# Experts' results added onto token rows in memory by scatters, with one normalisation before the routes

### Which function is being tuned?

```python
xn = layernorm(x)                                   # the caller's, no gamma
mu, var = mean(xn), mean((xn - mu) ** 2)
xn = (xn - mu) * rsqrt(var + 1e-5) * gamma + beta   # the block's own
logits = xn @ Wr + br                               # 8 experts
top_vals, top_idx = top_k(logits, 2)
w = softmax(top_vals)
y = sum over the two chosen e of  w_e * (gelu(xn @ W1[e] + b1[e]) @ W2[e] + b2[e])
x = x + y                                           # W1: 256 x 512, W2: 512 x 256
```

### What was edited?

`combine` and `slot_out` are gone. The rows in `slot_in` get two more columns (`SW = D + 2`): the token's number and the weight of this choice. Slots that no token takes hold the numbers of 128 spare rows. `dispatch` stages each row twice with the two columns, and SP stores each group of `rows_c` (residual plus biases) to a table `sums_dram` in memory. In `expert_rows`, DVE multiplies the tile's product by the weight column and copies the token numbers to an index buffer, and POOL, instead of the plain store, issues a scatter that adds the 128 rows onto `sums_dram` at those numbers. SP loads tile t only when `result(t-4)` is done, since the two columns are read there. At the end two transfers, on the queues of SP and ACT, copy `sums_dram` to `out` from memory to memory. The two normalisations become one, with the two reciprocal deviations worked out as one; the added epsilon moves from the root's bias into a DVE operation for all normalisations.

```diff
+SW = D + 2
...
-        self.slot_in = nc.dram_tensor("slot_in", [SLOT_TILES * P, D], F32, kind="Internal").ap()
-        self.slot_out = nc.dram_tensor("slot_out", [SLOT_TILES * P, D], F32, kind="Internal").ap()
+        self.slot_in = nc.dram_tensor("slot_in", [SLOT_TILES * P, SW], F32, kind="Internal").ap()
+        self.sums_dram = nc.dram_tensor("token_sums", [(NT + 1) * P, D], F32, kind="Internal").ap()
...
-                do(v.tensor_scalar(c.rstd[:, :], c.rstd[:, :], 1.0 / D, None, ALU.mult))
+                if normed_twice:
+                    do(v.tensor_scalar(c.rstd[:, :], c.rstd[:, :], 1.0 / D, None, ALU.mult))
+                    do(v.tensor_scalar(tmp, c.rstd[:, :], LN_EPS, LN_EPS * LN_EPS, ALU.mult, ALU.add))
+                    do(v.tensor_tensor(c.rstd[:, :], c.rstd[:, :], tmp, ALU.add))
+                else:
+                    do(v.tensor_scalar(c.rstd[:, :], c.rstd[:, :], 1.0 / D, LN_EPS, ALU.mult, ALU.add))
...
-                a.activation(c.rstd[:, :], c.rstd[:, :], ACT.Sqrt, bias=c.eps_col[:, 0:1]).then_inc(rooted, 1)
+                a.activation(c.rstd[:, :], c.rstd[:, :], ACT.Sqrt).then_inc(rooted, 1)
...
-                                 bc(zeros.unsqueeze(1), [P, SLOT_TILES, D])).then_inc(filled, 16)
+                                 bc(empty.unsqueeze(1), [P, SLOT_TILES, SW])).then_inc(filled, 16)
...
-                    v.memset(zeros, 0.0).then_inc(zeroed, 1)
+                    v.memset(empty, 0.0).then_inc(zeroed, 1)
+                    v.wait_ge(zeroed, 1)
+                    v.tensor_scalar(empty[:, D:D + 1], c.iota_p[:, 0:1], float(NT * P), None, ALU.add).then_inc(zeroed, 1)
...
-                    a.activation(rows[parity], c.rows_a[:, bass.ds(g * 2 * D, 2 * D)], ACT.Copy).then_inc(staged, 1)
+                    to = rows[parity].rearrange("p (t j d) -> p t j d", t=2, j=2)
+                    x = c.rows_a[:, bass.ds(g * 2 * D, 2 * D)].rearrange("p (t d) -> p t d", t=2)
+                    a.activation(to[:, :, :, 0:D], bc(x.unsqueeze(2), [P, 2, 2, D]), ACT.Copy).then_inc(staged, 1)
+                    a.activation(to[:, :, :, D], bc(ids[:, bass.ds(g * 2, 2)].unsqueeze(2), [P, 2, 2]),
+                                 ACT.Copy).then_inc(staged, 1)
+                    a.activation(to[:, :, :, D + 1], weights[:, bass.ds(g * 2, 2), :], ACT.Copy).then_inc(staged, 1)
...
+                pool.iota(ids, [[P, NT]], base=0, channel_multiplier=1,
+                          allow_small_or_imprecise_dtypes=True).then_inc(numbered, 1)
...
-                    pool.wait_ge(staged, g + 1)
+                    pool.wait_ge(staged, g * 3 + 3)
...
-                                                    rows[parity][0:n, u * D:(u + 1) * D], None).then_inc(landed[parity], 16)
+                                                    rows[parity][0:n, (u * 2 + j) * SW:(u * 2 + j + 1) * SW],
+                                                    None).then_inc(landed[parity], 16)
...
                     sp.sem_inc(sent, 1)
+                    sp.wait_ge(b_added, g + 3)
+                    sp.dma_start(c.sums_dram[bass.ds(g * 2 * P, 2 * P), :].rearrange("(t p) d -> p t d", p=P),
+                                 c.rows_c[:, bass.ds(g * 2 * D, 2 * D)].rearrange("p (t d) -> p t d", t=2)
+                                 ).then_inc(started, 16)
                 groups(sp, body)
                 sp.wait_ge(b1_loaded, 16)
+                sp.wait_ge(started, 16 * GROUPS2)
...
                     sp.wait_ge(turned, t + 1)
+                    sp.wait_ge(out_ready, t + 1)
                     sp.dma_start(x_in[:, u, :], c.slot_in[bass.ds(t * P, P), :]).then_inc(arrived[u], 16)
...
+                sp.wait_ge(out_free, S + 4)
+                sp.dma_start(out[0:N // 2, :].rearrange("(a b) d -> a (b d)", a=125),
+                             c.sums_dram[0:N // 2, :].rearrange("(a b) d -> a (b d)", a=125)).then_inc(written, 16)
+                sp.wait_ge(written, 32)
...
+                a.wait_ge(out_free, S + 4)
+                a.dma_start(out[N // 2:N, :].rearrange("(a b) d -> a (b d)", a=125),
+                            c.sums_dram[N // 2:N, :].rearrange("(a b) d -> a (b d)", a=125)).then_inc(written, 16)
+                a.wait_ge(written, 32)
...
-                    pe.wait_ge(out_ready, t + 1)
+                    pe.wait_ge(out_ready, t + 3)
...
-                for x, n in ((copied, 2), (biased, 2), (out_ready, 2)):
+                for x, n in ((copied, 2), (biased, 2), (out_ready, 4)):
...
-                    v.tensor_copy(y_out[:, slot, :], c.ps[:, (6 + u) * 512:(6 + u) * 512 + D]).then_inc(out_ready, 1)
+                    v.tensor_copy(token[:, slot:slot + 1], x_in[:, slot, D:D + 1]).then_inc(numbered, 1)
+                    v.tensor_scalar(y_out[:, slot, :], c.ps[:, (6 + u) * 512:(6 + u) * 512 + D],
+                                    x_in[:, slot, D + 1:D + 2], None, ALU.mult).then_inc(out_ready, 1)
...
-                    pool.wait_ge(out_ready, t + 3)
+                    pool.wait_ge(numbered, t + 1)
+                    pool.wait_ge(out_ready, t + 5)
                     pool.sem_inc(gate, 1)
-                    pool.dma_start(c.slot_out[bass.ds(t * P, P), :], y_out[:, slot, :]).then_inc(stored[slot], 16)
+                    pool.indirect_dma_start(c.sums_dram[:, :], bass.IndirectOffsetOnAxis(ap=token[:, slot:slot + 1], axis=0),
+                                            y_out[:, slot, :], None, compute_op=ALU.add).then_inc(stored[slot], 16)
                     pool.wait_ge(stored[slot], (t - slot) * 4 + 16)
                     pool.sem_inc(out_free, 1)
                 tiles(pool, 4, body)
-def combine(c, out):
...
-            layer_norm(c, c.rows_c, c.rows_a, "ln_x3")
-            layer_norm(c, c.rows_a, c.rows_a, "ln_tok", False, L1_ffn_gamma, L1_ffn_beta)
+            layer_norm(c, c.rows_c, c.rows_a, "ln_tok", False, L1_ffn_gamma, L1_ffn_beta, normed_twice=True)
...
-            expert_rows(c, b1_sb, L1_ffn_W2)
-            combine(c, out)
+            expert_rows(c, b1_sb, L1_ffn_W2, out)
```

More of the change, by code:

```diff
@@ L399, in tiles_of_ten, with layer_norm @@
             body(i * 10 + u)
-def layer_norm(c, src, dst, name, have_stats=False, gamma=None, beta=None, add_to=None):
+def layer_norm(c, src, dst, name, have_stats=False, gamma=None, beta=None, add_to=None,
+               normed_twice=False):
     nc = c.nc
@@ L2193, in dispatch @@
     nc = c.nc
-    rows = [c.scores[:, k * 512:(k + 1) * 512] for k in range(2)]
+    rows = [c.scores[:, 2048 + k * 4 * SW:2048 + (k + 1) * 4 * SW] for k in range(2)]
+    ids = c.scores[:, 0:NT]
+    weights = c.small[:, 0:2 * NT].rearrange("p (j t) -> p t j", j=2)
     b2_sb = c.scores[0:NE, 1024:1024 + D]
@@ L2208, in _ @@
             def _(a):
+                a.wait_ge(numbered, 1)
                 def body(g, parity, last):
@@ L2285, in _, with expert_rows @@
                 v.wait_ge(b_added, GROUPS2 + 2)
-def expert_rows(c, b1_sb, w2):
+def expert_rows(c, b1_sb, w2, out):
     nc = c.nc
@@ L2295, in expert_rows @@
     o = NE * K2 * D
-    x_in = c.rows_a[:, o:o + 4 * D].rearrange("p (b n) -> p b n", b=4)
-    x_t = c.rows_a[:, o + 1024:o + 1536].rearrange("p (b n) -> p b n", b=2)
-    y_out = c.rows_a[:, o + 1536:o + 2560].rearrange("p (b n) -> p b n", b=4)
+    x_in = c.rows_a[:, o:o + 4 * SW].rearrange("p (b n) -> p b n", b=4)
+    o += 4 * SW
+    x_t = c.rows_a[:, o:o + 512].rearrange("p (b n) -> p b n", b=2)
+    y_out = c.rows_a[:, o + 512:o + 1536].rearrange("p (b n) -> p b n", b=4)
     hid = c.scores[:, 0:1024].rearrange("p (b n) -> p b n", b=2)
@@ L2310, in expert_rows @@
         stored = [sem(f"stored{u}") for u in range(4)]
+        numbered, written = sem("numbered"), sem("written")
+        token = s.enter_context(nc.sbuf_tensor("exp_token", [P, 4], U32))
         def load_experts(eng, r):
@@ L2460, in _ @@
                 tiles(pool, 4, body)
-def combine(c, out):
-    nc = c.nc
-    RG = 8
-    ring = c.scores[:, 0:RG * D].rearrange("p (s d) -> p s d", d=D)
-    w0, w1 = c.small[:, 0:NT], c.small[:, NT:2 * NT]
-    with Semaphores(nc) as s:
-        def sem(n):
-            return s.sem(f"comb_{n}")
-        idx_ready, gate, added, written = sem("idx"), sem("gate"), sem("added"), sem("written")
-        landed = [sem(f"landed{u}") for u in range(RG)]
-        idx = s.enter_context(nc.sbuf_tensor("comb_idx_buf", [P, RG], U32))
-        with nc.Block() as block:
-            @block.gpsimd
-            def _(pool):
-                def body(g, parity, last):
-                    pool.wait_ge(added, g * 4 + 4)
-                    pool.sem_inc(gate, 1)
-                    pool.tensor_copy(idx[:, parity * 4:parity * 4 + 4], c.slots[:, bass.ds(g * 4, 4)]).then_inc(idx_ready, 1)
-                    pool.wait_ge(idx_ready, g + 1)
-                    pool.sem_inc(gate, 1)
-                    n = LAST_ROWS if last else P
-                    for k in range(2 if last else 4):
-                        slot = parity * 4 + k
```

(27 more changed lines are left out.)

5 lines of the change are left out of this document (3 added, 2 removed).

### Where does the old version spend its time?

One profiled execution on the slowest core, in us unless ns is written; L12 is line 12 of the kernel. 1 busy time (PEld: TensorE's weight loads), 2 busy tenths in 40 slices (PEclk: granted clock), 3 DMA queues, 4 the chain that ended last, 5 costly groups with the idle time before them and its releaser, 6 DMA issues. The chain is left out here.

```text
span 6207.1 us, 96224 instructions
## 1 busy us (share of the span) xinstructions
PE 4506.1 (73%) x23436; PEld 3414.0 (55%) x23437; DVE 3980.5 (64%) x7274; ACT 2028.5 (33%) x4727; POOL 2846.1 (46%) x2898
## 2 busy tenths in 40 slices
PE   0589999998689999999769498355556553539990
PEld 0466666666476666666669498344334332416650
DVE  4668888887668888888666566884444446613333
ACT  0135555555315555555333233210000000214430
POOL 0057777775027777777100100027777773151116
PEclk9999999999899999999989699777776675559995
DMA  6467666665347666666400110013333332121114
GB/s 90 138 179 200 191 189 191 191 191 150 102 146 202 195 192 190 189 190 192 122 15 0 55 51 2 20 55 104 104 104 102 102 104 55 53 102 61 62 53 124
DMA packets 352869, 738.20 MB, mean 119 GB/s; under 512 B 75533, under 2 KB 193809, under 8 KB 352477
## 3 DMA queue, kind: packets, MB, share of 16 engines
q0 software_dynamic: 189824, 588.23, 33.0%
q1 hardware_dynamic: 162782, 146.70, 8.3%
HBM read 634.25 MB, written 100.43 MB: 118 GB/s over the span
## 5 line engine op out<-in xcount | busy, mean ns | idle before, releaser
L966 POOL DMA_INDIRECT rows_a<-kv_scratch,att_idx x848 | 863.6, 1018 | 923.6 <-issue 554.4
L728 POOL DMA_INDIRECT rows_a<-k_scratch,sage_sum_idx x832 | 802.6, 965 | 856.0 <-issue 851.7
L966 POOL DMA_INDIRECT rows_c<-kv_scratch,att_idx x816 | 878.1, 1076 | 268.6 <-issue 242.9
L1424 PE MATMUL ps<-rows_a 128*128 128x258 f32 x1664 | 624.4, 541 | 461.0 <-DMA rows_a<-k_scratch,sage_sum_idx 305.3
L1104 PE MATMUL ps<-attention_rows_b,att_work 128*128 x3328 | 851.1, 396 | 53.9 <-DVE att_work L1212 36.7
L1023 ACT ACTIVATE attention_rows_b<-ps x1664 | 650.9, 391 | 588.4 <-PE ps L1118 412.7
L1424 PEld LDWEIGHTS ps<-rows_a 128*128 128x128 f32 x1664 | 423.9, 267 | 661.3 <-DVE sage_rows_b L1402 398.8
L1402 DVE TENSOR_TENSOR sage_rows_b<-sage_rows_b,ps 128x258 f32 x832 | 352.7, 424 | 569.5 <-PE ps L1424 376.0
L1104 PEld LDWEIGHTS ps<-attention_rows_b,att_work 128*128 128x128 f32 x3328 | 598.2, 192 | 169.4 <-issue 94.3
L1118 PE MATMUL ps<-rows_a,att_work 128*128 128x264 f32 x1696 | 514.7, 430 | 62.9 <-issue 51.7
L1118 PE MATMUL ps<-rows_c,att_work 128*128 128x264 f32 x1632 | 505.1, 429 | 35.9 <-issue 30.1
(11 more groups left out here) (395 smaller groups left out, 9371.3 us busy)
## 6 DMA issues: line engine op xcount, KB each, us to landing
kv_scratch<-rows_c SPq DMA_DIRECT2D x100, 256.0 KB
rows_a<-kv_scratch,att_idx POOLq DMA_INDIRECT x848
slot_in<-rows_c SPq DMA_DIRECT2D x1, 13568.0 KB
rows_a<-slot_in SPq DMA_DIRECT2D x106, 128.0 KB
slot_out<-rows_a POOLq DMA_DIRECT2D x106, 128.0 KB
rows_a<-k_scratch,sage_sum_idx POOLq DMA_INDIRECT x832, 2.8
rows_c<-kv_scratch,att_idx POOLq DMA_INDIRECT x816
h_scratch<-rows_a SPq DMA_DIRECT2D x2, 6400.0 KB
```

The source lines that it names most:

```text
L728: pool.indirect_dma_start(ring[:, slot, 0:D], None, table, bass.IndirectOffsetOnAxis(ap=idx[:, slot:slot + 1], axis=0)).then_inc(landed[sl ...
L966: pool.indirect_dma_start(r.halves[h][:, u, 0:KV], None, c.kv_dram[:, :], bass.IndirectOffsetOnAxis(ap=idx[:, slot:slot + 1], axis=0)).the ...
L1424: mm = pe.matmul(c.ps[:, to:to + nw], s_buf[:, q, u, :], rhs, start=True, stop=True)
```

### What were the times without the change?

| | |
|---|---|
| median of 3 runs | 6211.01 us (6207.54 to 6212.33) |
| the profiled execution's own time | 6208.77 us |
| its span, from the first to the last instruction | 6207.1 us |
| mean granted TensorE clock | 0.873 of full speed |
| busy: PE, DVE, POOL, ACT | 4506.1, 3980.5, 2846.1, 2028.5 us |
| DMA over the span | 738.20 MB, 119 GB/s |

### Did it help?

Faster: a run takes 1.6% less time than it did.

The kernel after takes 6108.74 us (median of 4 runs, 6107.75 to 6110.16), the kernel before, run beside it, 6209.27 (4 runs, 6207.21 to 6212.33): a ratio of 0.9838, with an interval of 0.9821 to 0.9855, about 100 us faster. 6074 was forecast, within 6030 to 6180. The profiled execution took 6110.16 us, its span is 6108.3.

A forecast was written before the change was run, and what follows sets the result against it. Bounds were taken by stage: DVE in the first normalisation, POOL in `dispatch` and `combine`, PE in `expert_rows`. The sum was 6208.8 - 30.5 + 0.9 + 1.1 - 106 = 6074 us, range 6030 to 6180.

The forecast's parts named there:

- likeliest case: Whole kernel: additions hidden in the experts' loop, end copies on five engines; 6074 us, chance 0.48.
- the paced loop: Experts' loop: POOL's wait for its addition's landing sets the pace; cycle 5.2 us costs 100 us, 6174; chance 0.24.
- the sixteen engines: End copies: run on all 16 DMA engines, 18 us plus 2 for start and end; 40 us less, 6034; chance 0.12.
- The normalisation: First normalisation stage: goes with its barrier, 30.9 us, two short operations of 0.21 us come back; net 30.5 us off.
- the cleared table: Clearing of the 13.6 MB table: longer rows could take five times the 50 us, still hidden under PE's work; zero.
- Dispatch: Stage `dispatch`: scatters cost nothing more, ACT's staging 0.84 us a group, hidden except for the first; 0.9 us added.
- the wait of the first group: Start of `dispatch`: POOL waits for ACT's longer staging of the first group; 0.9 us with its iota.
- The experts' loop: Stage `expert_rows`: addition's cycle 4.24 us, hidden under 4.25 us a tile; only the last landing later, 1.1 us added.
- The break-even of 4.25: Experts' loop: an addition's cycle costs nothing up to 4.25 us a tile; each 0.1 us above costs 10.5 us.
- The prediction's own sign of being wrong: Experts' loop: the prediction is wrong if an addition takes over 3.4 us from issue to landing.
- The tail: After the last landing: drain, `combine` and last store, 166.1 us, go; two copies, 60 us, come; 106 us off.
- The rule: End copies: DMA engines are the largest number up to 16 dividing both patterns' slowest dimension; 125 pieces give five, 58 us.

The follow-up runs named there:

- experiments 3 to 5: Changed kernel with transfers timed behind it (no time of its own); with end copies held to five engines, 6136.44 us; with two tables of sums, 6161.01 us.
- experiment 5: Changed kernel with two additions in flight over two tables of sums: 6161.01 us; with the last stage over 128 partitions instead of 125, 6064.90 us.

### Why the prediction came out as it did

The total lies in the range, but its likeliest case did not happen: two steps failed, +72.5 and -37 us, and that they have opposite signs, which brings the total within 35 us of the 6074, is luck. The two rivals named for them, the paced loop and the sixteen engines, both came true, and together they give what was measured: 6074 + 72 - 37 = 6109.

**The normalisation and the cleared table** went as worked out. The two operations that come back show as 0.19 and 0.21 us:

```profile
5250.01 0.19 DVE L440 TENSOR_SCALAR small<-rstd 128x50 f32<-128x50 f32 x1
5250.23 0.21 DVE L441 TENSOR_TENSOR rstd<-rstd,small 128x50 f32<-128x50 f32 x1
```

**Dispatch** cost 1.7 us instead of 0.9. ACT's wide copy is 1056 ns and its two small ones 0.19 each, 0.43 + 0.38 more for a group as worked out, hidden. The whole is not the wait of the first group alone: the first scatter is issued 0.34 us later in its stage than before, the last another 0.6, and POOL's drain at the end of the block takes 12.77 us (L2218) where it took 11.99; why the drain is longer is open.

**The experts' loop** is the step that failed: "the part of a gather after its issue of 0.95 us, since the issue is shared: 0.86, cycle 4.24 ... I take it as hidden". By the measurements: a plain scatter alone 2.68 and POOL's steps 0.78 make 3.46, against 3.4 predicted. (The 0.84 that the prediction took for these steps was a gap behind POOL's own index copy in `dispatch`, not behind a landing; that it came near 0.78 is luck.) The reading makes the data 0.75 us longer, for which 0.86 was taken. The issue, though, is not shared: adding takes POOL 0.59 us more, which had been put at nothing. The two are 1.34 of the 1.36 us between 2.68 and 4.04, where 0.86 had been put; 3.46 + 0.75 + 0.59 is 4.80. The loop's mean is 4.92; the load's traffic (0.13) is of the size of what is left. 0.67 us above 4.25 for 105 tiles is 70 us; a start 1.7 us later, which had no term, and a last landing 1.8 longer (1.1 predicted) make 73.6. The break-even of 4.25 and "each 0.1 us above 4.25 costs 10.5 us" held. The prediction's own sign of being wrong was met: the last addition landed 3.85 us behind its issue (6081.23 to 6085.08), over the 3.4 named there. The Trainium skill (Collectives: The Full Stack, on why ReduceScatter is half of AllGather) says, of collectives, that the adding step emits two read descriptors per chunk. I used it for the data alone and not for POOL's part. The trace agrees in kind: POOL's queue, in part 3 of the profile's page, has 194912 packets with the addition (first) and 184736 without (second), 96 more for each of 106 transfers, at the same bytes. That these packets are what lengthens POOL's issue is not shown by any run; the plain scatters of 106 rows in `dispatch` keep POOL as long (1.55 to 1.57 us).

```profile
q0 software_dynamic: 194912, 575.52, 34.3%
```

```profile
q0 software_dynamic: 184736, 575.52, 33.2%
```

**The tail**: "the copies are cut into 125 = 5 x 5 x 5 pieces, so I take five engines". The rule fits what could not merge (experiments 3 to 5: 125 partitions or 25 outer rows, five engines) and does not apply here: the contiguous copy is not moved in the pieces that it was written in. The row of the queue with one of the two copies shows 80 packets for 3.20 MB, 40 KB each, sixteen times five, where 125 pieces of 25 KB were written:

```profile
q10 hardware_dynamic: 80, 3.20, 0.2%
```

The Trainium skill (DMA: Bandwidth & Descriptors, why a DMA increments its semaphore by 16) says, beside the rule that I quoted, that software can split a contiguous pattern of a single dimension into an outer dimension that is a multiple of 16. The trace shows the like for a copy written in two dimensions: a share of 1.04 and 23.2 us for all of the tail. The rival's own figures, 18 us and 2, are 3.2 us short of it.

### What carries over to other kernels?

When a store becomes an adding scatter, look at whether its engine waits for each landing before the next issue: the cycle is the sum of issue, data and handover, and here it grew from 2.28 us for a plain store to 4.04 alone, and 4.8 with POOL's own waits. If that passes the loop's period, put two in flight over two tables, which here gave back all of the 70 us for 32 us more at the end (55.6 for 23.2, experiment 5). And before a transfer is priced, see on which dimension it is divided: 128 partitions or contiguous bytes ran on sixteen engines, 125 partitions on five.

### What did the runs show of the hardware?

An adding scatter of 128 rows keeps POOL 1.557 us, a plain one 0.97, and its data moves for 1.25 us against 0.5. With one in flight, a semaphore between a landing and the next issue cost 0.5 us, two waits that were fulfilled long before with one semaphore behind the issue 0.5 as well, two of each 0.7 to 0.8; a semaphore alone behind the issue cost nothing. Rows 48 KB apart are added as fast as neighbouring ones (4.01 and 4.06 us). A copy of 3.2 MB from memory to memory took 11.8 us when contiguous, though written in 125 pieces, and 29.6 when its order kept the pieces apart.
